# Attention inside one block: eight value products moved beside their neighbours

**Trace summary.** One profiled execution on the slowest core, in us unless ns is written; L12 is line 12 of the kernel. 1 busy time (PEld: TensorE's weight loads), 2 busy tenths in 40 slices (PEclk: granted clock), 3 DMA queues, 4 the chain that ended last, 5 costly groups with the idle time before them and its releaser, 6 DMA issues.

```text
span 373.2 us, 7147 instructions
## 1 busy us (share of the span) xinstructions
PE 323.8 (87%) x2800; PEld 181.7 (49%) x2800; DVE 262.1 (70%) x392; ACT 209.0 (56%) x387; POOL 30.4 (8%) x53
## 2 busy tenths in 40 slices
PE   2993687889999999899899899899898799989856
PEld 2663343545344445345445445445444374458844
DVE  4599284996688777887787787787784025367775
ACT  3323220216677767767777777777778607362721
POOL 2013431500000000000000000000000000000020
PEclk9998585855899999999999999999999779999998
DMA  7985635622500900910820730740000000000006
GB/s 236 388 253 162 184 104 159 137 75 48 83 3 4 138 5 5 126 18 4 123 23 4 110 33 4 100 45 4 4 2 3 4 0 3 0 2 0 2 0 226
DMA packets 14882, 26.33 MB, mean 71 GB/s; under 512 B 2577, under 2 KB 7825, under 8 KB 14705
## 3 DMA queue, kind: packets, MB, share of 16 engines
q1 hardware_dynamic: 14848, 25.88, 31.4%
HBM read 18.27 MB, written 7.90 MB: 70 GB/s over the span
## 4 chain that ended last, share of the span: by engine, by line
PE 62%; DVE 13%; issue 9%; ACT 7%; DMA 3%; SPq 3%; POOL 2%; POOLq 0%; ACTq 0%; DVEq 0%
PE unit_ps L536 19%; PE unit_ps L505 13%; PE slot_ps L435 11%; ACT probs L864 4%; DVE neg_max L1134 3%; DMA x_sb<-in_x 3%; PE slot_ps L594 2%; PE unit_ps L398 2%; PE slot_ps L444 2%; PE unit_ps L516 2%; PE unit_ps L594 2%; DVE neg_max L1137 2%; PE slot_ps L550 1%; DVE probs L1100 1%; PE slot_ps L462 1%
## 5 line engine op out<-in xcount | busy, mean ns | idle before, releaser
L864 ACT ACTIVATE probs<-unit_ps 128x512 f32<-128x512 f32 x288 | 158.1, 597 | 67.0 <-PE unit_ps L516 34.2
L1134 DVE TENSOR_REDUCE neg_max<-slot_ps 128x2 f32<-128x1024 f32 (+1 forms) x128 | 143.2, 1152 | 29.6 <-PE slot_ps L444 15.9
L435 PE MATMUL slot_ps<-k_stack,q_stack 56*128 56x512 f32 (+3 forms) x384 | 78.3, 444 | 15.0 <-DMA k_stack<-k_parts 7.6
L505 PE MATMUL unit_ps<-q_stack,k_stack 56*128 56x512 f32 (+3 forms) x384 | 72.3, 414 | 12.4 <-ACT probs L864 9.1
L536 PE MATMUL unit_ps<-probs,v_all 128*32 128x512 f32 (+3 forms) x768 | 79.6, 503 | 0.0
L435 PEld LDWEIGHTS slot_ps<-k_stack,q_stack 56*128 56x128 f32 x384 | 36.7, 202 | 49.5 <-DVE neg_max L1134 19.4
L505 PEld LDWEIGHTS unit_ps<-q_stack,k_stack 56*128 56x128 f32 x384 | 34.4, 192 | 51.9 <-ACT probs L864 46.8
L1137 DVE TENSOR_REDUCE neg_max<-slot_ps 128x4 f32<-128x512 f32 (+1 forms) x32 | 30.0, 953 | 10.7 <-PE slot_ps L444 10.6
L398 PE MATMUL unit_ps<-h_t,wqkv_sb 128*128 128x512 f32 x48 | 27.5, 734 | 0.0
L444 PE MATMUL slot_ps<-masks_sb 64*128 64x64 bf16 (+1 forms) x384 | 25.8, 215 | 0.0
L536 PEld LDWEIGHTS unit_ps<-probs,v_all 128*32 128x32 f32 x768 | 16.2, 108 | 15.1 <-ACT probs L864 6.9
(11 more groups left out here) (112 smaller groups left out, 286.7 us busy)
## 6 DMA issues: line engine op xcount, KB each, us to landing
q_parts<-early SPq DMA_DIRECT2D x16, 256.0 KB
q_stack<-q_parts SPq DMA_DIRECT2D x14, 256.0 KB
q_stack<-q_parts SPq DMA_DIRECT2D x18, 128.0 KB
x_sb<-in_x SPq DMA_DIRECT2D x4, 512.0 KB, 7.5
out_y<-x_sb SPq DMA_DIRECT2D x8, 256.0 KB, 2.5
k_stack<-k_parts SPq DMA_DIRECT2D x14, 128.0 KB
ropeq_sb<-in_rope_q SPq DMA_DIRECT2D x2, 768.0 KB, 8.8
k_stack<-k_parts SPq DMA_DIRECT2D x18, 64.0 KB
```

What stands on the lines that cost most here:

```text
L435: mm = nc.tensor.matmul(ps[:, at:at + width], q_stack[buf][rows, s, tile * P:(tile + 1) * P], k_stack[buf][rows, lo:hi], start=(i == 0), s ...
L505: last[r] = nc.tensor.matmul(banks[r][:, at:at + width], k_stack[buf][rows, kt * P:(kt + 1) * P], q_stack[buf][rows, s, q_lo:q_lo + width] ...
L864: nc.scalar.activation(probs[:, u % P_RING, :], unit_ps[:, u % 3, :], ACT.Exp).then_inc(unit_exp, 1)
L1134: nc.vector.tensor_reduce(into[:, :, heads[0]], bank[:, :, 0:width], AX.X, ALU.max, negate=True).then_inc(slot_max, 1)
```

**Old kernel.**

| what | value |
|---|---|
| median time | 372.64 us |
| the profiled execution: its own time, its span | 375.03 us, 373.2 us |
| TensorE matmuls (PE) busy | 323.8 us, 87% |
| VectorE (DVE) busy | 262.1 us, 70% |
| ScalarE (ACT) busy | 209.0 us, 56% |
| chain that ended last, PE's share | 62% |
| exponentials, line 864 | 288 of 597 ns |
| value products, line 536 | 768 matmuls, 79.6 us |

**Reference program.**

```python
h = _layernorm(x) * (1 + ca) + sa                       # x: (2, 1024, 256)
q, k, v = heads of h @ Wq, h @ Wk, h @ Wv               # 16 query heads, 4 key/value heads, 16 wide
q, k = rope(q), rope(k)
scores = einsum('bhqd,bhkd->bhqk', q, k) * scale + alibi
weights = softmax(where(causal, -inf, scores))
out = einsum('bhqk,bhkd->bhqd', weights, v)
x = x + ga * (out @ Wo)
h = _layernorm(x) * (1 + cb) + sb
x = x + gb * mixture_of_8_experts_top2(h)
```

**Change tried.** In `attend` four value products are issued later, each directly ahead of the next one, so that two of them follow one another without scores between. `weigh(n-1, 7)` goes from the head of the group to behind `pair(n, 2)`; `weigh(n, 1)` goes from behind `pair(n, 14)` to behind `pair(n, 18)`; `weigh(n, 3)` from behind `pair(n, 20)` to behind `pair(n, 22)`; `weigh(n, 5)` from ahead of `pair(n, 26)` to behind `pair(n, 28)`. `attend_last` is unchanged, and so are all waits and all work. Group 0 has no `weigh(n-1, 7)`, so 27 value products move.

```diff
             def attend(n):
 
-                if n > 0:
-                    weigh(n - 1, 7)
                 pair(n, 0)
                 slots_of(n + 1, 0, 1)
                 pair(n, 2)
                 if n > 0:
+                    weigh(n - 1, 7)
                     weigh(n - 1, 8)
...
                 pair(n, 14)
-                weigh(n, 1)
                 slots_of(n + 1, 8)
                 pair(n, 16)
                 slots_of(n + 1, 9, 10)
                 pair(n, 18)
+                weigh(n, 1)
                 weigh(n, 2)
                 slots_of(n + 1, 11)
                 pair(n, 20)
-                weigh(n, 3)
                 slots_of(n + 1, 12)
                 pair(n, 22)
+                weigh(n, 3)
                 weigh(n, 4)
                 slots_of(n + 1, 13)
                 pair(n, 24)
                 slots_of(n + 1, 14)
-                weigh(n, 5)
                 pair(n, 26)
                 slots_of(n + 1, 15, 16)
                 pair(n, 28)
+                weigh(n, 5)
                 weigh(n, 6)
```

**Forecast.** TensorE was taken as the bound where the change acts. From 372.6 us, 13 us for 27 moves were added and 2 us for VectorE's maxima taken off: 383.6, rounded to 383.5 us, range 375 to 389 us.

**Effect.** The kernel now needs 4.8% more time.

The changed kernel took 390.38 us (median of four runs, 387.71 to 394.85) against 371.86 us for the kernel before in the same comparison: a ratio of 1.0482, 95% interval 1.0418 to 1.0546. The run of 394.85 us (mean granted clock 0.908) counts as a slow one and is left out of that ratio. A second comparison gave 391.12 against 372.14 us, ratio 1.0471 (1.0363 to 1.0578).

A forecast was written before the change was run, and what follows sets the result against it.

The forecast's parts named there:

- The bound: In a period of attention TensorE was taken as the bound, busy 27.26 of 29.00 us, ScalarE 21.89, VectorE 23.38.
- The wait for the exponential: At pairs 24 and 26, without the product, the next pair comes 0.45 us sooner and TensorE idles about 0.55 us.
- One move: Moving one value product in attention loses near 0.5 us net; for 27 moves 13 us.
- The saved switch: Merging two value products gives back one TensorE switch between the two kinds of matmul, taken as 0.1 us.
- The way to the other side: Rival: in attention each product-score switch costs about 0.2 us, 27 saved, no wait: 367.6 us; chance 0.08 (faster by over 1%).
- I take 2 us off: Right behind the merged bursts, waits for VectorE's maxima may shrink as VectorE catches up during 2 us of products: minus 2 us.

**Why the prediction was wrong in its size.**

The main cause of the slowdown: between two neighbouring pairs of scores TensorE has to wait for others whatever it does, and the moved products had filled that time. Taken away, they let the next pair come only 0.2 to 0.6 us sooner, and behind their neighbour they cost 0.85 us again. Most of what is waited for is the exponential: over six periods TensorE's waits for exponentials grew from 6.1 to 17.4 us. A period of attention took 30.66 us instead of 28.49, which over seven groups is about 15 us of the 18.5 us between the medians (390.38 against 371.86 us). With exponentials and maxima cut short in both orders, three of the four moved products of a period cost 0.20 us together instead of 1.53 us.

- The bound. TensorE was said to be the bound, at 27.26 of 29.00 us busy. It was near to being it, but its order also held waits for ScalarE, VectorE and DMAs just long enough to be covered. Cutting the four products to slivers in the old order took 2.9 us of work out of a period and shortened it by 1.27 us.
- The wait for the exponential, at the pairs 24 and 26. Said: the pair comes 0.45 us sooner and TensorE idles 0.55 us. Measured: 0.43 us sooner, 0.49 us idle. This held.
- One move said to cost 0.5 us, 27 moves 13 us. Measured: 0.43, 0.55, 0.55 and 0.65 us at the four places, 14.6 us in all. Nearly right; the place of step 7, at the border of two groups, costs most. There the pair 0 waited 0.74 us for an exponential, 4.82 us behind the turn of the row maxima; the DMAs of these maxima, which it waits for too, take some 4.7 us from that turn in the runs where they end last, so they had ended by this estimate only 0.15 us before.
- The saved switch, 0.1 us. Measured: 0.15 us (16 matmuls in 1.85 us against 8 in 1.00). That this is so near is in part luck: the rows it was taken from, 0.43 and 0.39 us, differ by 0.04 us. The way to the other side put 0.2 us on each switch and saw no wait appear; no run gives the 0.2 us, and the waits did appear.
- The step that failed is "I take 2 us off", for a VectorE that catches up behind the bursts so that TensorE waits less for its maxima. Nothing came off: over six periods these waits went from 3.0 to 3.2 us. During a double burst VectorE runs out of scores, because only two banks of them exist: it was idle for 1.57 us during one burst, then had 4.08 us of maxima in a row, and TensorE waited 0.30 us for one of those at the thinned place. VectorE's idle time ahead of its large maxima went from 29.6 to 45.1 us. With exponentials made short in both orders, 1.82 of the 2.18 us per period stayed, with waits for maxima and for DMAs in place of those for exponentials. The prediction's picture of one wait was too simple; three waits ended nearly together, and the exponential's was the last of them at the places of steps 3, 5 and 7 of the changed kernel (0.61, 0.49 and 0.74 us).
- Left out of the sum, and the largest part of the miss, is what the periods don't hold, 3.9 us; TensorE's clock is the one thing seen to move time there. The runs of one and the same kernel whose clock is on record span 370.56 to 375.42 us before and 387.55 to 394.85 us after, the slower ones at the lower mean granted clock. In one of two traces of the changed kernel the clock fell to 1.2 GHz for some 7 us in the middle of attention, which cost 3.0 us. The Trainium skill, page "TensorE: Matmul & The Clock Gate", section "Part 1: The HAM clock gate", describes two levels and a gate that TensorE's activity opens; the traces agree with the two levels (1.00 and 0.50 in windows inside one), and what they show of activity is that TensorE had been busy 3.06 of the 4.00 us before the fall. The same stretch of another period, 3.06 of 4.00 us as well, kept its 1.00, so the runs don't settle that the idle time caused the fall.

So the forecast was 11.0 us of loss (383.6 - 372.6), and the medians lie 18.5 us apart, 7.5 us more: 2.0 us for the term of VectorE's maxima, 1.6 us for the four places (14.6 instead of 13), and 3.9 us outside the periods. Without the 2 us and with the measured places the sum would have been 372.6 + 14.6 = 387.2 us. In the two traces, behind the last moved product, the changed kernel took 52.23 us where the kernel before took 50.67 us, at mean clocks of 0.87 and 0.90. That the rest is all clock, and how much low clock the change brings with it, is not shown and stays open.

**What to carry to other kernels.**

Work that stands between a producer and its consumer is not free to move because it depends on neither: first ask what would be waited for in its place, and count every wait that ends there, since the second one takes over when the first is shortened. Merging two fillers saved one switch here (0.15 us) and cost 0.43 to 0.65 us net at each place by the latencies that it uncovered, and meanwhile it starved VectorE, which is fed through two banks. The price of a reordering in a periodic loop is best read from one recurring event per period, which here repeated to 0.05 us while total times spread over 5 us.

**What was not expected of the hardware.**

The granted clock of TensorE can fall to half in the midst of the attention: in the slower trace of the changed kernel it read 0.98 in a window of 4 us with TensorE busy for 3.06 us, then 0.50 in the next with 4.00 us busy, and the same stretch of other periods, in this run and in another, did not lose it with the same 3.06 us. And a product cut from 512 to 64 columns still held TensorE for 0.29 us where the whole one held it for 1.00 us, so that an eighth of the columns cost more than a quarter of the time.
